# Attention, experts and two more layers on one core: the prologue ahead of the expert chunks, put in another order

## The diff under test

The keys are computed in columns as the queries are, and turned by TensorE behind their cube. Softplus gets its own small load. The norm's application for the second half's first norm and for one part of the first half's second norm is ScalarE's. The residual add is GpSimd's. The rests of the weights 1 to 7 stand elsewhere in GpSimd's program, each chunk's rounded rows are read ahead of the whole ones, and the order of the programs of ScalarE, VectorE and TensorE changes. The sums of the second half's sixth powers and the router follow the first chunk, and the second attention's product of weights and keys stands behind chunk 6. Declarations, packing and the removed helpers are cut.

```diff
-WARM = [5, 1, 3, 2, 8, 0]
+WARM = [8, 3, 1, 3, 5]
...
-        logits_ps = [val_ps[1], side1]
+        kT_ps, v_ps, k_turn_ps, wqk_ps = gate_ps[0], gate_ps[1], expert_ps[1], side1
+        logits_ps = [side0, side1]
...
+            def x1_add(k):
+                h, t0, t1 = PARTS0[k]
+                pool.wait_ge(att0_read, k + 1)
+                nc.gpsimd.tensor_tensor(x1[h][:, t0:t1, :], x_in[h][:, t0:t1, :], att0[h][:, t0:t1, :],
+                                        ALU.add).then_inc(x1_ready, 1)
             for k in (0, 1):
                 rstd(ln0(k, 0), *PARTS0[k][1:])
             w1_rest(0)
             k_root()
             rstd(ln0(2, 0))
-            w1_rest(1)
             for k in (0, 1):
                 q_root(k)
             for k in (0, 1):
+                x1_add(k)
+            for k in (0, 1):
                 rstd(ln0(k, 1), *PARTS0[k][1:])
+            pool.wait_ge(ln_ready[ln0(1, 1)], 2)
+            w1_rest(1)
             w1_rest(2)
             w1_rest(3)
             q_root(2)
-            w1_rest(4)
+            for e in (4, 5):
+                w1_rest(e)
+            x1_add(2)
+            w1_rest(6)
             rstd(ln0(2, 1))
-            for e in range(5, EXPERTS):
-                w1_rest(e)
+            w1_rest(7)
             for k, which in LN1_ORDER:
                 rstd(ln1(k, which), *PARTS[k][1:])
                 if (k, which) == (0, 1):
+                    pool.wait_ge(x2_added, TILES * (B * EXPERTS - 1))
...
-            def k_squares(src, dst, ready, row, done):
-                act.wait_ge(ready, 1)
-                for b in range(B):
-                    nc.scalar.activation(dst[:, b, :], src[:, b, :], ACT.Square,
-                                         accum_out=k_sums[:, row, b:b + 1]).then_inc(done, 1)
+            def k_first():
+                act.wait_ge(kT_ps_ready, 1)
+                act.wait_ge(sp_ready, 1)
+                nc.scalar.activation(k_relu[:, :], kT_ps[:, 0:B * CTX], ACT.Relu, bias=bias_inv_sp[:, 1:2],
+                                     scale=inv_sp[:, :]).then_inc(k_relu_ready, 1)
+                act.wait_ge(k_relu_ready, 1)
+                nc.scalar.activation(k_sq[:, :], k_relu[:, :], ACT.Square, bias=eps_inv_sp[:, :]).then_inc(k_sq_ready, 1)
+            def k_sixth():
+                act.wait_ge(k_cube_ready, 1)
+                nc.scalar.activation(k_six[:, :], k_cube[:, :], ACT.Square).then_inc(k_six_ready, 1)
+            def ln0_apply(k, which):
+                h, t0, t1 = PARTS0[k]
+                i = ln0(k, which)
+                act.wait_ge(ln0_shift_ready, which + 1)
+                for t in range(t0, t1):
+                    nc.scalar.activation(ln_out[i][:, t, :], (x1 if which else x_in)[h][:, t, :], ACT.Identity,
+                                         bias=ln0_shift[which][:, t:t + 1], scale=ln_rstd[i][:, t:t + 1]).then_inc(ln_ready[i], 1)
             def ctx1_reads():
...
                 h, t0, t1 = PARTS0[k]
                 if h:
-                    act.wait_ge(xn2_lo_ready, h)
                     act.wait_ge(logits_ready, h)
+                else:
+                    act.wait_ge(xn2_lo_ready, k + 1)
...
             def xn2_rounded(k):
                 h, t0, t1 = PARTS0[k]
+                act.wait_ge(lnT_ps_ready, ln0(k, 1) + 1)
...
-            act.dma_start(row_sb[:, :], rows).then_inc(rows_in, 16)
+            act.dma_start(vec[:, :], vecs).then_inc(vecs_in, 16)
             nc.scalar.preload_act_table_set("natural_log_exp_and_others")
             softplus()
             nc.scalar.preload_act_table_set("silu_and_others")
+            k_first()
+            xn1_columns(0)
+            k_sixth()
             w_hi(0)
-            for k in (0, 1):
-                xn1_columns(k)
-            k_squares(k_div, k_sq, k_div_ready, 0, k_sq_ready)
-            k_squares(k_cube, k_six, k_cube_ready, 1, k_six_ready)
-            for k in (0, 1):
-                q_first(k)
-            for k in (0, 1):
-                q_square(k)
-            w_hi(1)
+            q_first(0)
+            xn1_columns(1)
+            q_square(0)
+            q_first(1)
+            q_square(1)
             for k in (0, 1):
                 q_sixth(k)
             ctx1_reads()
+            ln0_apply(2, 0)
             xn1_columns(2)
+            w_hi(1)
             q_first(2)
-            wqk_read()
             q_square(2)
-            q_sixth(2)
-            w_hi(2)
+            ln0_apply(0, 1)
+            for k in (0, 1):
+                xn2_rounded(k)
             for k in (0, 1):
                 xn2_whole(k)
-            for k in (0, 1):
-                xn2_rounded(k)
-            keep_att0()
+            q_sixth(2)
             for n in range(B * CHUNKS):
                 silu(n)
-                if n == 0:
+                if n == 1:
+                    keep_att0()
                     route_tanh(0)
-                if n in (1, 3, 5, 7, 9):
-                    w_hi(3 + n // 2)
+                if n in (0, 1, 3, 5, 7, 9):
+                    w_hi(2 + (n + 1) // 2)
+                if n == 8:
+                    wqk_read()
...
+            def first_norm_and_softplus(i, t0, t1):
+                dve.wait_ge(x_loaded[0], 16)
+                for t in range(t0, t1):
+                    last = nc.vector.bn_stats(ln_stats[i][:, t, :], x_in[0][:, t, :])
+                sums_done = mark(last)
+                dve.wait_ge(vecs_in, 16)
...
+                sp_done = mark(nc.vector.scalar_tensor_tensor(out=sp[:, :], in0=vec[:, 0:1], scalar=0.0, in1=sp_ln[:, :],
+                                                              op0=ALU.max, op1=ALU.add))
+                dve.wait_ge(dve_chain, sums_done)
+                for t in range(t0, t1):
+                    last = nc.vector.bn_aggr(ln_mv[i][:, t, :], ln_stats[i][:, t, :])
+                mv_done = mark(last)
+                dve.wait_ge(dve_chain, sp_done)
+                inv_done = mark(nc.vector.reciprocal(inv_sp[:, :], sp[:, :]))
+                dve.wait_ge(dve_chain, mv_done)
+                nc.vector.tensor_scalar(ln_var[i][:, t0:t1], ln_mv[i][:, t0:t1, 1], LN_EPS, None,
+                                        ALU.add).then_inc(var_ready, 1)
+                dve.wait_ge(dve_chain, inv_done)
                 nc.vector.tensor_scalar(eps_inv_sp[:, :], inv_sp[:, :], FOCUS_EPS, None, ALU.mult)
-                nc.vector.tensor_tensor(bq_inv_sp[:, :], inv_sp[:, :], small[:, a + 1:b], ALU.mult).then_inc(sp_ready, 1)
...
+                nc.vector.tensor_scalar(bias_inv_sp[:, :], vec[:, 1:3], inv_sp[:, :], None, ALU.mult).then_inc(sp_ready, 1)
...
             def keys_cube():
-                dve.wait_ge(k_sq_ready, B)
-                nc.vector.tensor_tensor(k_cube[:, :, :], k_sq[:, :, :], k_div[:, :, :], ALU.mult).then_inc(k_cube_ready, 1)
+                dve.wait_ge(k_sq_ready, 1)
+                nc.vector.scalar_tensor_tensor(out=k_cube[:, :], in0=k_relu[:, :], scalar=eps_inv_sp[:, :], in1=k_sq[:, :],
+                                               op0=ALU.add, op1=ALU.mult).then_inc(k_cube_ready, 1)
+            def values():
+                dve.wait_ge(v_ps_ready, 1)
+                dve.wait_ge(rest_in, 16)
+                a, b = PACK["bv"]
+                nc.vector.tensor_tensor(v_ones[:, :, 0:C], v_ps[0:CTX, 0:B * C].rearrange("p (b c) -> p b c", b=B),
+                                        small[0:CTX, a:b].unsqueeze(1).broadcast_to([CTX, B, C]), ALU.add).then_inc(kv_read, 1)
...
-                    last = nc.vector.tensor_scalar(k_feat[:, b, :], k_cube[:, b, :], k_factor[:, b:b + 1], None, ALU.mult)
-                last.then_inc(k_feat_ready, 1)
+                nc.vector.tensor_tensor(k_feat[:, :, :], k_turn_ps[0:CTX, C:C + B * C].rearrange("p (b c) -> p b c", b=B),
+                                        k_factor[:, :].unsqueeze(2).broadcast_to([CTX, B, C]),
+                                        ALU.mult).then_inc(k_feat_ready, 1)
...
-                link(nc.vector.tensor_tensor(x1[h][:, t0:t1, :], x_in[h][:, t0:t1, :], att0[h][:, t0:t1, :], ALU.add))
-            def xn2_rest(h):
-                dve.wait_ge(xn2T_ready, h + 2)
-                dve.wait_ge(xn2_hi_ready, h + 2)
...
+            def xn2_rest(k):
+                h, t0, t1 = PARTS0[k]
+                dve.wait_ge(xn2_hi_ready, k + 1)
+                if h:
+                    dve.wait_ge(xn2T_ready, k + 1)
+                whole = xn2T[:, cols0(k)] if h else xn2T_ps[k][:, 0:(t1 - t0) * P]
...
                                         ALU.subtract).then_inc(xn2_lo_ready, 1)
...
-            for k in (0, 1):
-                ln_begin(x_in[0], ln0(k, 0), *PARTS0[k][1:])
-            softplus_end()
-            for k in (0, 1):
-                ln_end(x_in[0], ln0(k, 0), *PARTS0[k][1:])
-            keys_first()
+            first_norm_and_softplus(ln0(0, 0), *PARTS0[0][1:])
+            ln_begin(x_in[0], ln0(1, 0), *PARTS0[1][1:])
```

(198 more changed lines are left out.)

24 lines of the change are left out of this document (10 added, 14 removed).

## The computation

```python
def _focused_feature_map(x, scale):
    x = jax.nn.relu(x) + EPS
    x = x / scale                                  # scale = softplus(scale)
    x_norm = jnp.linalg.norm(x, axis=-1, keepdims=True)
    xp = x ** FOCUS                                # FOCUS = 3
    return xp / jnp.linalg.norm(xp, axis=-1, keepdims=True) * x_norm
...
# layer 1: linear attention over 77 context rows, 16 heads of 8
q = _focused_feature_map(q_in @ Wq + bq, sp); k = _focused_feature_map(ctx @ Wk + bk, sp); v = ctx @ Wv + bv
z = 1.0 / (einsum('bhic,bhc->bhi', q, k.sum(axis=2)) + EPS)
out = einsum('bhic,bhcd->bhid', q, einsum('bhjc,bhjd->bhcd', k, v)) * z[..., None]
...
x = x + _L0_xattn_ref(_layernorm(x), ctx_1024, ctx_1024, ...)
x = x + _L0_ffn_ref(_layernorm(x), Wr, W1, W2)     # 8 experts of 256, top 2, all computed
x = x + _L1_xattn_ref(_layernorm(x), ctx_1024, Wq, Wkv)
x = x + _L1_ffn_ref(_layernorm(x), W1, b1, W2, b2) # ternary weights, gelu
```

## Baseline

| what | value |
|---|---|
| time, median of 3 runs | 127.89 us (127.23 to 127.95) |
| time of the profiled execution | 127.42 us |
| its span | 125.6 us |
| TensorE (PE) busy | 117.6 us, 94% |
| VectorE (DVE) busy | 85.4 us, 68% |
| ScalarE (ACT) busy | 56.8 us, 45% |
| GpSimd (POOL) busy | 26.6 us, 21% |
| the chain that ended last | PE 77%, DVE 8%, DMA 4%, issue 3%, ACT 3% |
| granted TensorE clock | 1.0 throughout |

### Its profile

The page is one execution under the profiler, slowest core; times in us unless marked ns, Lnnn a source line. Parts: engine busy times, 40 slices in busy tenths (PEclk is TensorE's granted clock), DMA queues, the critical chain, the costliest instruction groups (busy, mean ns, idle before and its releaser), DMA issues.

```text
span 125.6 us, 2223 instructions
## 1 busy us (share of the span) xinstructions
PE 117.6 (94%) x738; PEld 102.2 (81%) x738; DVE 85.4 (68%) x312; ACT 56.8 (45%) x118; POOL 26.6 (21%) x34
## 2 busy tenths in 40 slices
PE   6999898799999995999999999999999997899991
PEld 6387868888988984989889889898898896678991
DVE  0867999576558983767865967954746789988511
ACT  4648515656343331152711322296313155794740
POOL 1425732704070029200000002000000042404400
PEclk9999999999999999999999999999999999999999
DMA  4999230040400000000000000000000000000022
GB/s 116 300 312 383 73 124 5 0 125 0 125 0 5 3 0 0 0 3 0 5 0 0 0 0 0 5 0 0 3 0 0 5 0 0 0 0 0 0 89 84
DMA packets 3469, 5.54 MB, mean 44 GB/s; under 512 B 386, under 2 KB 1666, under 8 KB 3459
## 3 DMA queue, kind: packets, MB, share of 16 engines
q1 hardware_dynamic: 3456, 5.41, 13.4%
q10 hardware_dynamic: 2, 0.00, 0.0%
HBM read 4.88 MB, written 0.52 MB: 43 GB/s over the span
## 4 chain that ended last, share of the span: by engine, by line
PE 77%; DVE 8%; DMA 4%; issue 3%; ACT 3%; SPq 1%; POOL 1%; DVEq 0%
PE expert_ps L1084 22%; PE gate_ps L1049 6%; PE val_ps L1052 6%; PE val_ps L1049 6%; PE gate_ps L1052 6%; PE gate_ps L1050 6%; PE val_ps L1050 6%; DMA w_raw<-w 4%; PE side L1162 3%; DVE ln_stats L578 2%; DVE x L751 1%; PE val_ps L943 1%; ACT s_exp L472 1%; PE expert_ps L1162 1%; DVE x_in L799 1%
## 5 line engine op out<-in xcount | busy, mean ns | idle before, releaser
L462 ACT ACTIVATE silu_g<-gate_ps 128x512 f32<-128x512 f32 x32 | 19.0, 598 | 44.1 <-PE gate_ps L1052 38.5
L1084 PEld LDWEIGHTS expert_ps<-w_sb,gated 128*128 128x128 f32 x248 | 30.0, 192 | 1.4
L1084 PE MATMUL expert_ps<-w_sb,gated 128*128 128x128 f32 x248 | 30.1, 275 | 0.0
L740 DVE TENSOR_TENSOR gated<-val_ps,silu_g 128x512 f32<-128x512 f32 x32 | 22.1, 690 | 11.2 <-PE val_ps L1052 10.6
L313 POOL TENSOR_TENSOR ln_rstd<-ln_var,neg_half_power 128x2 f32<-128x2 f32 (+1 forms) x12 | 10.3, 859 | 75.6 <-DVE ln_var L585 75.5
L751 DVE SCALAR_TENSOR_TENSOR x<-expert_ps,route,x 128x128 f32<-128x128 f32 x54 | 15.2, 343 | 9.1 <-PE expert_ps L1084 6.6
L1049 PE MATMUL gate_ps<-xn_hi,w_lo 128*128 128x512 f32 x32 | 14.0, 438 | 1.3 <-issue 1.3
L1052 PE MATMUL val_ps<-xn_lo,w_hi 128*128 128x512 f32 x32 | 12.7, 396 | 0.0
L1052 PE MATMUL gate_ps<-xn_lo,w_hi 128*128 128x512 f32 x32 | 12.7, 396 | 0.0
L1049 PE MATMUL val_ps<-xn_hi,w_lo 128*128 128x512 f32 x32 | 12.7, 396 | 0.0
L1050 PE MATMUL gate_ps<-xn_hi,w_hi 128*128 128x512 f32 x32 | 12.6, 394 | 0.0
(11 more groups left out here) (212 smaller groups left out, 183.2 us busy)
## 6 DMA issues: line engine op xcount, KB each, us to landing
w_raw<-w SPq DMA_DIRECT2D x8, 256.0 KB, 4.6
w_sb<-w SPq DMA_DIRECT2D x8, 128.0 KB, 4.5
x_in<-x SPq DMA_DIRECT2D x2, 256.0 KB, 3.8
tw_raw<-ternary_w SPq DMA_DIRECT2D x1, 512.0 KB, 6.5
small<-pack SPq DMA_DIRECT2D x1, 338.0 KB, 5.2
small<-pack SPq DMA_DIRECT2D x1, 334.0 KB, 3.1
out<-y SPq DMA_DIRECT2D x1, 256.0 KB, 3.3
out<-y SPq DMA_DIRECT2D x2, 128.0 KB, 1.7
```

What stands on the lines that cost most here:

```text
L462: nc.scalar.activation(silu_g[n % SG][:, :], gate_ps[n % 2][:, :], ACT.Silu).then_inc(silu_ready, 1)
L740: nc.vector.tensor_tensor(gated[n % SW][:, :], val_ps[n % 2][:, :], silu_g[n % SG][:, :], ALU.mult).then_inc(gated_ready, 1)
L1084: last = nc.tensor.matmul(expert_bank(g, t)[:, t * P:(t + 1) * P], gated[(CHUNKS_PER_EXPERT * g + c) % SW][:, t * P:(t + 1) * P], w2_sb[:, ...
```

## A guess before measuring

The prediction took the first 26 us, a ScalarE-VectorE-TensorE chain, as what counts, with TensorE full behind it; -3.7 + 1.7 + 0.2 - 1.3 = -3.1 us took 127.9 to 124.8 us, range 123.0 to 126.7.

## Timing with the edit

New time over old: 0.9549, so faster.

The changed kernel took 122.3 us (median of four runs, 121.49 to 122.82) against 127.92 us before: a ratio of 0.9549, 95% interval 0.9462 to 0.9637, so 5.6 us or 4.5% faster. The profiled execution took 121.9 us, its span fell from 125.6 to 120.1 us.

A forecast was written before the change was run, and what follows sets the result against it.

The forecast's parts named there:

- the first 26 us: Chain from ScalarE to VectorE to TensorE ahead of the expert chunks, where the change was said to act; an earlier start lasts.
- stall of 1.33 us: TensorE idle at 47.2 us, awaiting GpSimd's weight rest behind a root; one more rest ahead should remove it, 1.3 us.
- 2.0 us net: Start of the chunks: 3.7 us off the first chunk's start, less 1.7 us returned between chunks 0 and 1.
- The queries follow the conversion at once, 1.5 us: ScalarE's first query relu directly follows the weights' conversion, the keys going ahead; 1.5 us saved, allowing for the second half's copy.
- The second half's rows leave VectorE, 1.1 us: Normalised rows just ahead of the first half's attention go from VectorE to ScalarE; 1.1 us saved.
- the four terms of the prologue: Savings before the first chunk: queries 1.5, rows 1.1, residual add 0.43, whole-column copies 0.66 us; 3.7 us together.
- One residual add, 0.43 us: The add leaves VectorE for GpSimd, perhaps slower there, but the first part's runs under the second part's work; 0.43 us.
- The whole-column copies behind the rounded ones, 0.66 us: Before the first chunk, two whole-column copies come behind the rounded ones that chunks need first; 0.66 us saved.
- 1.7 us given back by the sums and the router, 0.2 us by the product: Sums (0.79 us) and router (0.90 us) move between chunks 0 and 1; second attention's key product moves among the chunks.
- The way to the other side, late weight rests: GpSimd delivers rests late; three chunk stalls of over 1 us each end at 129 us; chance of slower 0.05.

## Looking back

### Why the prediction was wrong

Forecast were 124.8 us with 123.0 as the lower end; measured were 122.3. The direction was right, and the gain of 5.6 us was nearly twice the 3.1 us forecast.

The step that failed is the one that let the change act on the first 26 us and, behind them, on nothing but one stall of 1.33 us. The runs showed two more gains there, which the sum put at nothing, 1.5 us together. At the tail 0.79 us are gained, because GpSimd's bias add no longer stretches a small operation of VectorE; and 0.73 us come from the pace of the chunks' matmuls, which goes with where the tiles lie. With these two the sum would have been 123.3 us. The other 0.9 us are terms taken too small: 2.0 us net were forecast for the start of the chunks and 2.70 measured at the second one, and the stall gave 1.57 us in place of 1.33.

The main cause of the measured outcome is the earlier start of the chunks, 2.70 us of the span's 5.5 at the second chunk, and it rests on the keys being done while ScalarE still waits for the first weights. With the conversion alone put back ahead of the keys, the first chunk started 4.7 us later, and the kernel ran at 0.9883 of the old time in place of 0.9549. This is more than the prologue had gained: the first query relu came 3.1 us later, and another 1.8 us arose in a stretch in most of which TensorE, which had waited 2.4 us, was granted 1.2 GHz. So the run shows that the gain hangs on this order. How much of it the keys' new form in columns gives was not run by itself.

Point by point:

- **The queries follow the conversion at once, 1.5 us.** Right in mechanism, a little small: the relu moved from 10.89 to 8.90 us, and the last of the first half's query sums ends 1.65 us earlier (15.21 to 13.56).
- **The second half's rows leave VectorE, 1.1 us.** Wrong as a term of a sum. With the rows alone given back to VectorE the span stayed at 120.1 us, because VectorE waits 0.74 us for the second half's squares in the changed kernel and that wait took the work up. Two paths, the first half's attention and norm on VectorE and the second half's queries on ScalarE and TensorE, end at nearly the same time, so a load taken from one has no price of its own. That the four terms of the prologue came near the measured gain all the same is in part luck.
- **One residual add, 0.43 us.** Incomplete: two adds leave VectorE (0.43 and 0.42 us), and a folded multiplication by the small constant (0.16 and 0.17 us) with them, while the second add takes 0.73 us on GpSimd. With rows and adds both given back the kernel took 1.04 us more than with the rows alone. That is the adds' price once the rows have used up the slack; what they are worth without the rows was not run.
- **The whole-column copies behind the rounded ones, 0.66 us.** In the changed kernel's trace the order is as forecast, and the chunk starts 0.06 us behind the last rounded copy, but it was not tried by itself. The four terms together were put at 3.7 us for the first chunk; 4.42 were measured.
- **1.7 us given back by the sums and the router, 0.2 us by the product.** Right: 1.72 and 0.26 us.
- **The stall of 1.33 us vanishes.** Right (two weight rests, not one more, now go ahead of that root), and the slow matmul behind it went too: 1.57 us.
- **The way to the other side, late weight rests.** None came: the trace has no wait of TensorE for a rest behind the first chunk, and the old stall is gone.
- **Left out: the bias add held back, 0.79 us.** The diff has the line, and the old timeline the sign for it, a 128x4 operation of 1.22 us that lies exactly under GpSimd's 1.27 us add. Let loose again in the changed kernel, the add stretched this operation to 1.04 us and the tail by 0.67 us. Held back in the old kernel, it left the operation at 0.16 us and the tail at 6.37 us in place of 7.15. The old kernel with this line and the earlier weight rests alone gained about 2.5 us, which bears out the stall and the tail together (2.36 us).
- **Left out: the pace of the chunks, 0.73 us.** It belongs to no step of the change. New, smaller and removed tiles shift what lies behind them in SBUF; three unused tiles in the old kernel that give the weights and rows the new offsets gave the new pace and 0.7 to 0.9 us. Which of the tiles does it is open.

### What to carry to other kernels

Where two engines' paths end together, look for the wait at the join before pricing work that leaves one of them; what is saved there counts only up to the other path's end. A short operation with a long duration in the old trace may be a waiting one, as the 1.22 us here against 0.16: compare it with its like in the same trace, look what ran on VectorE's or GpSimd's side at the same time, and move the long operation to where nobody waits. When tiles are added or dropped, compare the spacing of matmuls that the change doesn't touch, or the layout's effect is taken for the change's.

### What the runs showed of the hardware

A VectorE operation with two inputs in SBUF, 0.16 us alone, took 1.22 and 1.04 us under a GpSimd add, and ended with it. The Trainium skill, "SBUF — State Buffer", section "Who interferes with whom", says that such a VectorE instruction contends with a GpSimd instruction that reads SBUF, and that the loser blocks for the whole of it. By that rule the shift's end at 104.44 us, within 0.01 us of the add's (103.16 + 1.27 = 104.43), is the expected one, and the traces agree for this add. It goes the other way too: GpSimd's root of 128x2 numbers, 0.70 us in the changed kernel, took 1.12 us in the old one and 1.24 us with rows and adds given back, each time begun under VectorE's cube of 0.74 us. But not every such pair blocks: in the changed kernel a cube of 128x256 numbers, also with two inputs in SBUF, ran from 10.46 to 10.94 us within a GpSimd root (10.29 to 10.99) and took 0.48 us, as long as with GpSimd idle. Blocking for the whole of the instruction is not what that row shows; there the measurement decides.

Back-to-back 512-column matmuls start every 0.233 us or every 0.228 us at a granted clock of 1.0, by where their tiles lie in SBUF (4.59 and 4.53 us an expert, with equal instructions). The Trainium skill, "TensorE: Matmul & The Clock Gate", section "Back-to-back issue gap", gives N/2.4 + 2.5 ns, 216 ns for 512 columns, for matmuls by themselves, and about 131 ns in a stream with weight loads. Neither spacing here reaches either figure, and that section names no effect of the address; the measurement decides.
